# Two transformer layers in one launch: the second attention layer rebuilt on pairs of heads

## The diff under test

The heads of the second attention are taken two at a time. The stacks of a pair lie in the two halves of the 128 partitions (4 rows for the maxima and 48 for the products each), and the two score matmuls of a pair use 52 contraction rows each, one in the upper half and one in the lower, into two neighbouring banks. The causal mask is added by four small matmuls for each pair, from an identity and masks cut in halves, and this now also holds for the row scores, so that a plain maximum over the two banks follows, one VectorE operation for both heads. The maxima are placed for each half with a copy of its own. Row scores run a fixed number of items ahead of key scores, in two pairs of banks shared with the turned maxima; key scores rotate through three banks. The six part layouts are written to DRAM already replicated, and each is read back with fewer transfers; for the second layer each part is sent in two transfers (even and odd channels). In the first layer the order of the parts changes, the loads of q go ahead of the last parts of k, and the subtraction that makes pe_lo moves behind the first group's work on GpSimd. The keep-warm matmuls around the first maxima of the second layer are gone.

```diff
+HALF = P // 2
+PAIRS = GH // 2
+COPIES = {"q": ((1, 1, 3), (4, 1, 2), (0, 1, 1)), "k": ((0, 2, 3), (1, 4, 2), (3, 1, 1))}
+FRONT_PARTS = (("q", 0), ("q", 1), ("k", 0), ("q", 2), ("k", 1), ("k", 2))
...
+        halves = sb("halves", [P, 2, 3 * P], BF16)
...
+        banks = ctx.enter_context(nc.psum_tensor("bank", [P, 8 * S], F32))
+        bank = [banks[:, i * S:(i + 1) * S] for i in range(8)]
...
+        def send_part(queue, scratch, side, i, part, sent):
+            first, step, n = COPIES[side][i]
+            rows = scratch.rearrange("(r d) h s -> r (d h) s", d=DH)[first:first + step * (n - 1) + 1:step]
+            queue.dma_start(rows.rearrange("n p s -> p n s"),
+                            part[:, :].unsqueeze(1).broadcast_to([P, n, part.shape[1]])).then_inc(sent, 16)
+        def send_parts(sp, order):
             for name, i in order:
+                sp.wait_ge(f_act.sem, f_act.at(f"{name}_{i + 1}"))
+                send_part(sp, parts_d[name], name, i, (part_q if name == "q" else part_k)[i], parts_out[name])
+        def load_heads(sp, name, heads, landed):
+            sp.dma_start((qs if name == "q" else ks)[0:KC, heads, :], parts_d[name][:, heads, :]).then_inc(landed[name], 16)
+        def load_first(sp, name):
+            sp.wait_ge(parts_out[name], 16 * SPLIT)
+            load_heads(sp, name, slice(0, GH), first_in)
+        def send_pair_part(sp, name, i):
+            side, tag = name, name + "1"
+            first, step, n = COPIES[side][i]
+            part = (part_q if side == "q" else part_k)[i]
+            rows = pairs_d[tag].rearrange("c (r d) p s -> r c (d p) s", d=DH)[first:first + step * (n - 1) + 1:step]
+            for c in range(2):
+                sp.dma_start(rows[:, c].rearrange("n m s -> m n s"),
+                             part[c:P:2, :].unsqueeze(1).broadcast_to([HALF, n, S])).then_inc(parts_out[tag], 16)
+        def load_pairs(sp, name, pairs, landed):
+            for c in range(2):
+                rows = slice(HALF * c + GH, HALF * c + GH + KC)
+                sp.dma_start((qs if name == "q" else ks)[rows, pairs, :], pairs_d[name + "1"][c, :, pairs, :]
+                             ).then_inc(landed[name + "1"], 16)
...
-            send_parts(sp, f_act, "", [(name, i) for i in range(SPLIT) for name in "qk"])
-            load_stacks(sp, "")
+            send_parts(sp, FRONT_PARTS[:4])
+            load_first(sp, "q")
+            send_parts(sp, FRONT_PARTS[4:])
+            load_first(sp, "k")
+            for name in "qk":
+                load_heads(sp, name, slice(GH, H), others_in)
...
+            for c in range(2):
+                for half in range(2):
+                    here, there = slice(HALF * c, HALF * (c + 1)), slice(HALF * half, HALF * (half + 1))
+                    sp.dma_start(halves[here, half, 0:P], identb[there, :]).then_inc(halves_loaded, 16)
+                    sp.dma_start(halves[here, half, P:3 * P], masks[there, 0:2 * P]).then_inc(halves_loaded, 16)
...
-            nc.gpsimd.memset(qs[KM:KM + GH, :, :].rearrange("p h s -> p (h s)").bitcast(U32), 0
-                             ).then_inc(rows_cleared, 1)
-            g.wait_ge(rows_cleared, 1)
+            for c in (0, HALF):
+                nc.gpsimd.memset(qs[c:c + GH, 0:H // 2, :].rearrange("p h s -> p (h s)").bitcast(U32), 0
+                                 ).then_inc(rows_cleared, 1)
+                for pair in range(PAIRS):
+                    one = c + 2 * pair + c // HALF
+                    nc.gpsimd.tensor_copy(ks[c:c + GH, pair:H // 2:PAIRS, :], ident[c:c + GH, one:one + 1].unsqueeze(2)
+                                          .broadcast_to([GH, SETS, S])).then_inc(rows_cleared, 1)
+            g.wait_ge(rows_cleared, ROWS_MADE)
...
-            send_parts(sp, d_act, "1", [(name, i) for i in range(SPLIT) for name in "qk"])
-            load_stacks(sp, "1")
+            for i in range(SPLIT):
+                for name in "qk":
+                    sp.wait_ge(d_act.sem, d_act.at(f"{name}_{i + 1}"))
+                    send_pair_part(sp, name, i)
+            for name in "qk":
+                sp.wait_ge(parts_out[name + "1"], 16 * 2 * SPLIT)
+                load_pairs(sp, name, slice(0, PAIRS), first_in)
+            for name in "qk":
+                load_pairs(sp, name, slice(PAIRS, H // 2), others_in)
...
+        ROW_ITEMS = PAIRS * NB
+        max_order = [("rows", 0, m) for m in range(ROW_ITEMS)]
+        for n in range(1, SETS):
+            max_order += [("rows", n, 0), ("turn", n - 1, 0), *[("rows", n, m) for m in range(1, ROW_ITEMS)]]
+        max_order.append(("turn", SETS - 1, 0))
+        AHEAD = ROW_ITEMS + 4
+        def max_banks(at):
+            return 2 + 2 * (at % 2)
+        def exp_bank1(e):
+            return bank[(0, 1, 6)[e % 3]]
...
-            def row_scores(n, m):
-                h, ib = m // NB, m % NB
-                hh, dst = GH * n + h, bank[EXP_BANKS + m % MAX_BANKS]
+            def bank_free(at):
+                if at >= 2:
+                    kind, n, m = max_order[at - 2]
+                    if kind == "rows":
+                        pe.wait_ge(m1_used, ROW_ITEMS * n + m + 1)
+                    else:
+                        pe.wait_ge(m1_negated, n + 1)
+            def row_scores(n, m, first):
+                pair, ib = PAIRS * n + m // NB, m % NB
                 if n == 0 and m == 0:
-                    pe.wait_ge(first_in["q1"], 16 * SPLIT)
-                    pe.wait_ge(first_in["k1"], 16 * SPLIT)
-                    pe.wait_ge(rows_cleared, 1)
+                    pe.wait_ge(first_in["q1"], 16 * 2)
+                    pe.wait_ge(first_in["k1"], 16 * 2)
+                    pe.wait_ge(halves_loaded, 16 * 8)
+                    pe.wait_ge(rows_cleared, ROWS_MADE)
                     pe.wait_ge(d_act.sem, d_act.at("v"))
                 if n == 1 and m == 0:
-                    pe.wait_ge(others_in["q1"], 16 * SPLIT)
-                    pe.wait_ge(others_in["k1"], 16 * SPLIT)
-                wait_from(pe, m1_used, UNITS * n + m - MAX_BANKS + 1)
+                    pe.wait_ge(others_in["q1"], 16 * 2)
+                    pe.wait_ge(others_in["k1"], 16 * 2)
                 i0, w = ib * P, (ib + 1) * P
-                mm(dst[:, 0:w], qs[:, hh, i0:w], ks[:, hh, 0:w], start=True, stop=True, skip_group_check=True
-                   ).then_inc(m1_ready, 1)
-            def turn_maxima(n):
+                for c in range(2):
+                    rows = slice(HALF * c, HALF * c + GH + KC)
+                    mm(bank[first + c][:, 0:w], qs[rows, pair, i0:w], ks[rows, pair, 0:w], start=True, stop=False,
+                       skip_group_check=True)
+                for half in range(2):
+                    skip = HALF * half
+                    for c in range(2):
+                        rows = slice(HALF * c, HALF * (c + 1))
+                        last = mm(bank[first + c][:, i0 + skip:w], halves[rows, half, 0:P],
+                                  halves[rows, half, 2 * P + skip:3 * P], start=False, stop=half == 1,
+                                  skip_group_check=True)
+                last.then_inc(m1_ready, 1)
+            def turn_maxima(n, first):
                 pe.wait_ge(m1_padded, n + 1)
-                wait_from(pe, m1_negated, n)
                 for ib in range(NB):
-                    last = mm(bank[6][:, tile(ib)], max_pad1[:, ib, :], identb[:, :], start=True, stop=True)
+                    last = mm(bank[first][:, tile(ib)], max_pad1[:, ib, :], identb[:, :], start=True, stop=True)
                 last.then_inc(m1_turned, 1)
-            def key_scores(g, u):
-                jb, h = u // GH, u % GH
-                hh, dst, j0 = GH * g + h, bank[u % EXP_BANKS], jb * P
-                if u == 0:
-                    pe.wait_ge(m1_placed, g + 1)
-                wait_from(pe, e1_used, UNITS * g + u - EXP_BANKS + 1)
-                mm(dst[:, j0:S], ks[:, hh, j0:j0 + P], qs[:, hh, j0:S], start=True, stop=False, skip_group_check=True)
-                mm(dst[:, j0:j0 + P], identb[:, :], mask_t_low, start=False, stop=True, skip_group_check=True
-                   ).then_inc(e1_ready, 1)
+            def max_item(at):
+                kind, n, m = max_order[at]
+                bank_free(at)
+                if kind == "rows":
+                    row_scores(n, m, max_banks(at))
+                else:
+                    turn_maxima(n, max_banks(at))
+            def key_scores(g, s):
+                jb, pair = s // PAIRS, PAIRS * g + s % PAIRS
+                j0, e = jb * P, UNITS * g + 2 * s
+                if s == 0:
+                    pe.wait_ge(m1_placed, 2 * (g + 1))
+                for c in range(2):
+                    wait_from(pe, e1_used, e + c - 2)
+                    rows = slice(HALF * c, HALF * c + GH + KC)
+                    mm(exp_bank1(e + c)[:, j0:S], ks[rows, pair, j0:j0 + P], qs[rows, pair, j0:S], start=True, stop=False,
```

(122 more changed lines are left out.)

31 lines of the change are left out of this document (13 added, 18 removed).

## The computation

```python
# x: (8, 512, 128); each layer: adaLN, attention, adaLN, feed-forward, with residuals
x = x + ga * L0_attn(h)      # 16 heads of 8 channels, relative positions
x = x + gb * L0_ffn(h)       # 2 shared experts and 8 routed ones, all computed
x = x + ga * L1_attn(h)      # below
x = x + gb * L1_ffn(h)

def L1_attn(x):              # differential attention: 16 score heads of 8 channels, 8 value heads of 16
    q = (x @ Wq.T).reshape(B, S, 16, 8).transpose(0, 2, 1, 3) * 8 ** -0.5
    k = (x @ Wk.T).reshape(B, S, 16, 8).transpose(0, 2, 1, 3)
    v = (x @ Wv.T).reshape(B, S, 8, 16).transpose(0, 2, 1, 3)
    scores = einsum('bhqd,bhkd->bhqk', q, k)
    attn = softmax(scores + causal, axis=-1).reshape(B, 8, 2, S, S)
    w = attn[:, :, 0] - lam * attn[:, :, 1]
    o = rmsnorm(w @ v) * (1 - LAMBDA_INIT)
    return o.reshape(B, S, 128) @ Wo.T
```

## Baseline

| | before |
|---|---|
| time, median of 3 runs | 356.92 us (355.46 to 359.12) |
| profiled execution, its own time | 356.88 us |
| its span, slowest core | 355.1 us (all cores 349.3 to 355.1) |
| granted TensorE clock, mean of the slowest core | 0.953 |
| TensorE busy | 315.4 us (89%) |
| VectorE busy | 242.0 us (68%) |
| ScalarE busy | 152.1 us (43%) |
| GpSimd busy | 83.8 us (24%) |
| parts sent to loads landed, first layer | first matmul on them starts at 28.81 us |
| second layer: first row score / first exponential / last weighed value | 273.88 / 285.71 / 327.96 us |

### Its profile

The page is one execution under the profiler, slowest core; times in us unless marked ns, Lnnn a source line. Parts: engine busy times, 40 slices in busy tenths (PEclk is TensorE's granted clock), DMA queues, the critical chain, the costliest instruction groups (busy, mean ns, idle before and its releaser), DMA issues.

```text
span 355.1 us, 5688 instructions; the slowest of 8 cores (349.3 to 355.1 us)
## 1 busy us (share of the span) xinstructions
PE 315.4 (89%) x2189; PEld 171.0 (48%) x2189; DVE 242.0 (68%) x657; ACT 152.1 (43%) x299; POOL 83.8 (24%) x85
## 2 busy tenths in 40 slices
PE   2866989999999999997979999999894888887993
PEld 1353545764576457654635444444441234333553
DVE  3876998767886788634635667889861888854443
ACT  2671104334433443443523676787340056656120
POOL 6606617225622663230350000000100000000000
PEclk9997999999999999998999699999999599999898
DMA  7643700122002201220100052000123400000001
GB/s 170 213 139 107 182 8 0 31 48 73 4 30 61 61 0 31 61 59 3 30 2 0 0 184 57 0 3 0 48 70 109 100 1 2 0 2 1 3 0 30
DMA packets 8694, 17.05 MB, mean 48 GB/s; under 512 B 1177, under 2 KB 4513, under 8 KB 8170
## 3 DMA queue, kind: packets, MB, share of 16 engines
q1 hardware_dynamic: 8666, 16.68, 16.8%
HBM read 14.63 MB, written 2.05 MB: 47 GB/s over the span
## 4 chain that ended last, share of the span: by engine, by line
PE 69%; DVE 16%; ACT 6%; DMA 4%; issue 3%; SPq 1%; POOL 0%; DVEq 0%; ACTq 0%; POOLq 0%
PE bank L647 15%; PE bank L672 5%; PE bank L651 4%; PE bank L609 3%; PE bank L1435 3%; PE bank L1423 3%; PE bank L1230 3%; PE bank L223 3%; DVE row_max L745 3%; PE bank L1231 3%; PE bank L1232 2%; DVE bank L1481 2%; PE bank L1246 2%; PE bank L1244 2%; PE bank L1245 2%
## 5 line engine op out<-in xcount | busy, mean ns | idle before, releaser
L1027 ACT ACTIVATE prob<-bank 128x512 f32<-128x512 f32 x64 | 38.3, 598 | 78.8 <-DVE bank L773 78.5
L647 PE MATMUL bank<-a_lo,pe_hi 128*128 128x128 bf16 (+3 forms) x176 | 46.9, 267 | 0.0
L647 PE MATMUL bank<-a_hi,pe_hi 128*128 128x128 bf16 (+3 forms) x176 | 46.4, 268 | 0.0
L647 PE MATMUL bank<-a_hi,pe_lo 128*128 128x128 bf16 (+3 forms) x176 | 46.1, 266 | 0.0
L745 DVE TENSOR_REDUCE row_max<-bank 128x1 f32<-128x512 f32 x64 | 44.0, 689 | 1.7
L1584 ACT ACTIVATE prob<-bank 128x512 f32<-128x512 f32 (+3 forms) x64 | 25.7, 438 | 33.6 <-PE bank L1424 32.7
L1481 DVE CUSTOM_DVE_ANT_0 bank<-bank,band 128x128 f32<-128x128 f32 (+1 forms) x64 | 29.4, 522 | 12.8 <-PE bank L1407 12.6
L1182 DVE TENSOR_TENSOR hid_lo<-hid,hid_hi 128x512 bf16<-128x512 f32 x40 | 27.4, 690 | 10.4 <-ACT hid_hi L1203 9.9
L773 DVE COPY_PREDICATED bank<-pick,bank 128x128 f32<-128x128 uint32 x64 | 18.6, 291 | 22.2 <-PE bank L647 21.8
L1210 ACT ACTIVATE hid<-bank,up_b 128x512 f32<-128x512 f32 x40 | 26.9, 696 | 15.7 <-PE bank L1232 15.6
L223 PE MATMUL bank<-pe_hi,identb 128*128 128x512 bf16 x119 | 31.0, 407 | 0.0
(11 more groups left out here) (298 smaller groups left out, 707.7 us busy)
## 6 DMA issues: line engine op xcount, KB each, us to landing
ring<-in_up_w SPq DMA_DIRECT2D x10, 256.0 KB, 2.6
ring<-in_down_w SPq DMA_DIRECT2D x10, 256.0 KB, 2.6
w_all<-w_d SPq DMA_DIRECT2D x2, 1024.0 KB, 6.8
q_d<-part_q SPq DMA_DIRECT2D x6, 128.0 KB, 2.2
k_d<-part_k SPq DMA_DIRECT2D x6, 128.0 KB, 1.9
late<-in_late SPq DMA_DIRECT2D x1, 740.0 KB
qs<-q_d SPq DMA_DIRECT2D x2, 288.0 KB
ks<-k_d SPq DMA_DIRECT2D x2, 288.0 KB
```

What stands on the lines that cost most here:

```text
L647: product = mm(out_ap, pe_part[:, table + j0:table + j0 + P], a_part[par][:, h, cols], start=False, stop=last and i == 2, skip_group_check ...
L1027: nc.scalar.activation(prob[jb % 2][:, h, :], exp_bank[u % 2][:, :], ACT.Exp, scale=SCALE).then_inc(exp_used, 1)
```

## Timing with the edit

Run time went up by 3.0%.

| | before | after |
|---|---|---|
| time, median of 4 runs | 358.02 us (355.46 to 359.12) | 367.92 us (367.49 to 368.31) |
| ratio | | 1.0298, 95% interval 1.0269 to 1.0327 |
| span of the profiled execution, slowest core | 355.1 us | 366.1 us |
| TensorE busy | 315.4 us | 316.4 us |
| VectorE busy | 242.0 us | 240.1 us |

The time was forecast at 346.5 us, within 341 to 353.

The account below looks back on a forecast made before the run. VectorE was taken to set the second attention's pace; three groups and the last at -2 us each, the stretch ahead -2, first layer -1.5, transfers +1 gave -10.5 us: 346.5 us, within 341 to 353.

Parts of the forecast that it names:

- Paired operations: Second attention: both row halves run at once on TensorE, and a plain maximum takes 689 ns against 720 masked, at 512 columns.
- the four widths of a pair: Second attention: plain maxima of two heads over four widths were put at about 3.0 us, 6.0 us a group.
- 7.7 us of VectorE a group: Second attention: maxima 6.0 us plus placing 1.7 us, instead of 8.8 us, with no separate reads to wait on.
- The group's time: Second attention: a group of four heads takes about 9 us instead of about 11; TensorE and ScalarE need about 7 each.
- Three groups at -2 us and a last one at -2 us: Second attention: each of the four groups was to get 2 us shorter.
- the rival's way: Second attention's groups: halves not at once, or clock at 0.53; over 12 us a group, about 361 us; chance of slower 0.06.
- The first layer: First layer's loads: shorter loads were to save about 1.5 us.
- Ahead of the first exponential: Second attention, the 11 us stretch at half clock before its first exponential: was to get 2 us shorter.
- The second layer's transfers: Second layer: twelve instead of six transfers out were to cost 1 us more.

## Afterwards

### Why the prediction was wrong

**The main cause.** The kernel was forecast to gain 10.5 us and lost 9.9. By the medians of the cores it lost 8.6 us ahead of the second attention's first row score, and another 3.5 us from there to its end, where 10 us were to be gained. The largest single loss, about 5 us, comes from four copies of 4 partitions each that GpSimd now makes after the first attention (the rows that select a head's maximum). They hold VectorE's operations up on the only path to the experts: 1.2 us ahead of the output projection and 4.0 us from there to the first expert matmul (1.7 us of these is the delay itself, the rest a clock of 0.50 behind it). With those copies made by ScalarE instead, and nothing else changed, the latter stretch fell from 12.6 to 8.8 us, its value of before, and the experts did not grow. (The ratio fell from 1.030 to 1.021, but in that run the clock was also higher in the last groups, where the edit does not act.) The new order and transfers of the first layer add about 2 us: with them put back alone, the time from the first q to the last weighing of values fell from 167.0 to 164.8 us. The longer transfers to the second layer's stacks add 1.9 us or more, and the lower clock in the paired groups 3.6 us (with filler matmuls that keep it at 1.00, the four groups fell from 46.6 to 42.9 us).

**Paired operations: right.** The forecast said that the two halves of the array run at once and that a plain maximum costs VectorE less. Two matmuls of 512 columns ended within 0.38 us, where one took 0.38 us before, and VectorE's work in a group fell from 9.24 to 8.01 us. The Trainium skill, "TensorE: Matmul & The Clock Gate", section "Part 3: Packing small matmuls — row/col tiling", says that small matmuls placed on different tiles of the array run concurrently; the trace agrees, with 0.38 us for two. The forecast's 3.0 us for the four widths of a pair was a slip in the sum: its own reading, 0.53 us for 512 columns and 0.16 us fixed, gives 3.3 us, and 3.29 were measured. So its 7.7 us of VectorE a group should have been 8.3; the trace has 8.01.

**The group's time: wrong, and this is the largest term that failed.** The forecast named VectorE as the engine that sets the pace, took its work down, and put a group of four heads at 9 us instead of 11. At full clock the second group took 10.4 us. With the maxima's work halved as well, 2.3 us less for VectorE, it fell to only 9.6 us. Two things were missed. TensorE was as busy as VectorE before (9.54 and 9.24 of 11.0 us); it was put at 7 us a group and was busy 8.59. The 64 small mask matmuls of a group take 7.5 us (partly beside others), where 16 took 3.2 us before; no run leaves them out, so what they cost is open. And at each of the four key blocks TensorE, in order, waits for the exponentials and weighs for up to 1.06 us, while ScalarE and VectorE wait for scores (0.99 and 1.98 us at one block). A busy share of 85% is not the same as setting the pace. Three groups at -2 us and a last one at -2 us became -0.5 us for all four, and that only at full clock. In the last group there are no maxima to save, and its forecast gain had no source: 11.1 us at full clock against 11.0 before.

**The clock: named only as the rival's way, and it came in part.** The forecast had the other side at half clock throughout, 361 us. What happened is a half clock in parts. The change takes out the fillers ahead of the first group. Before, the clock was low there too, but back at 1.00 by the first group or soon in it; now it was 0.50 in all of that stretch and 0.74 over the first group. The last turn of the maxima stands where TensorE has to wait 2.00 us for VectorE; on the core shown the clock fell to 0.50 behind it and the last group took 12.7 us. The first layer and the rows came on top, so the time went past the rival's 361 us too.

**Ahead of the first exponential: forecast -2 us, measured +0.4.** The maxima of the first group did get faster (6.7 instead of 7.3 us), but twelve row items, a pair of heads and a block of queries each, are queued ahead of the first key score. The chain of waits of after shows what this does (start us, us, what):

```profile
291.01 0.42 DVE qs L1584
...
291.46 0.70 DVE row_max L1566
...
292.21 0.60 PE bank L1473
292.81 0.16 PE bank L1479 x3
292.97 0.43 PE bank L1506 x2
```

The maxima are placed at 291.43 us. The first key score (L1506) stands behind a row item that needs one more reduction to free its banks, and starts only at 292.79 us in the timeline.

**The first layer: forecast -1.5 us, measured +2.** Fewer and larger transfers were counted as a gain. But the queue is in order, and the load of q now stands ahead of the last two parts of k. Timeline of after, the queue that issues them:

```profile
22.95 0.33 SPq L265 DMA_DIRECT2D q_d<-part_q  x1
...
25.91 0.32 SPq L276 DMA_DIRECT2D qs<-q_d  x1
...
26.28 0.93 SPq L265 DMA_DIRECT2D k_d<-part_k  x2
...
29.63 0.32 SPq L276 DMA_DIRECT2D ks<-k_d  x1
...
35.81 0.61 PE L631 MATMUL bank<-ks,qs 128*128 128x512 bf16 x1 [1.91 <-DMA ks<-k_d]
```

The load waits until q's parts have landed, so k's last two, ready at about 23.6 and 25.0 us, leave only at 26.28 us. The load of k then takes 6.13 us to land beside the others, and TensorE waits 1.91 us for it. That is not yet the 2 us: counted from the first q, the median core starts its first matmul on k only 0.6 us later (17.2 instead of 16.65 us). The rest goes with the clock. On every core the clock was still 0.50 for 1.4 to 5.9 us behind that matmul, where six of eight cores before had the full clock from it on. Later, in the last quarter of the heads, it fell for 3.4 us on five of eight cores, before on two, and on none of the twelve cores seen with the first layer put back. Which of the first layer's edits brings this second fall was not tested.

**The second layer's transfers: right in kind, forecast +1 us, measured +1.9.** Twelve sends of 0.6 us each take 10.3 us from q's matmul to their end, where six of 0.33 us took 6.5 us. The loads, two transfers each and not three, give back part of it. This stretch scatters: the six other kernels with the same transfers showed medians of 15.2 to 16.8 us, against 15.3 in the changed kernel and 13.4 before.

**GpSimd's rows: missed.** They were read in the diff as work in idle time of an idle engine and had no term in the sum. With about 5 us they are the largest loss. Of the 4.0 us from the output projection on, the held norm is 1.7 us; the other 2.2 us are matmuls at a clock of 0.50, which fell just behind the 1.51 us in which TensorE waited for the norm. The Trainium skill, "SBUF — State Buffer", section "SBUF: two separate sides", says that VectorE and GpSimd share a pair of ports (to SBUF, the on-chip memory) as an exclusive lock, held for a whole instruction, and that a VectorE operation with two SBUF inputs meets it only against a GpSimd operation that reads SBUF. The traces agree: clears beside subtractions of two SBUF inputs cost nothing (three in 1.87 us), copies hold them up (2.25 and 2.29 us for one that takes 0.69).

### What to carry to other kernels

Before a VectorE operation is made cheaper, halve it and see whether the stage gets shorter: a share of 85% says nothing of who waits for whom around an in-order queue. Work for an idle GpSimd is not free because the engine is idle: here a clear cost nothing, while a copy of 2 us held a VectorE operation beside it up by 1.2 to 1.6 us, on the critical path and in the experts alike. Look also at what such a delay does to TensorE's clock, as more than half of the 4 us came from there. A load that waits for its own sends must not stand ahead of other sends in the same queue, and whoever takes filler matmuls out has to look at the granted clock of the stage behind them.

### What the runs showed of the hardware

- A GpSimd copy that touches only 4 of 128 partitions (2048 elements in each, 1.9 to 2.4 us) was enough to hold VectorE's work on all 128 up: a product that takes 0.43 us took 1.60 us, and subtractions of 0.69 us took 2.25 and 2.29 us. GpSimd's clears of as many elements did not, and a VectorE operation that reads a PSUM bank was not held up by a copy (0.36 us in both kernels).
- TensorE waited 6.6 us for the second layer's stacks. The clock fell to 0.50 in that wait and stayed there for 20.5 us (279.1 to 299.6 us on the core shown), though TensorE was busy 8.05 of the 12.0 us behind the wait. With one filler matmul after each row item (busy 11.51 of 12.40 us) it was back at 1.00 before the first exponential.
